# Attention exponentials over 1,536 columns, an early first head, and joined last stages

### Which function is being tuned?

```python
# 1: differential attention, 8 heads, each two softmaxes with q, k of 8 and v of 16 columns
q = (x @ Wq).reshape(b, n, 16, 8).transpose(0, 2, 1, 3) * 8 ** -0.5
k = (x @ Wk).reshape(b, n, 16, 8).transpose(0, 2, 1, 3)
v = (x @ Wv).reshape(b, n, 8, 16).transpose(0, 2, 1, 3)
attn = softmax(einsum('bhqd,bhkd->bhqk', q, k)).reshape(b, 8, 2, n, n)
lam = exp(sum(lq1 * lk1)) - exp(sum(lq2 * lk2)) + lam_init
o = einsum('bhqk,bhkd->bhqd', attn[:, :, 0] - lam * attn[:, :, 1], v)
o = ((o - mean(o)) * rsqrt(var(o) + 1e-5) * ln_g + ln_b).transpose(0, 2, 1, 3).reshape(b, n, e) @ Wo
# 2: feed-forward with ternary weights, 128 -> 512 -> 128, gelu between
h = gelu(ternary_linear(x, w_up)); y = ternary_linear(h, w_down)
# 3: similarity to 512 keys
s = clip(einsum('nh,ih->ni', l2(layernorm(x) * w + b), l2(k_weight)), -1 + 1e-6, 1 - 1e-6)
y = l2(einsum('ni,ih->nh', (1 - arccos(s) / pi) ** 9, q_weight)) + bias
# 4: 32 routed experts of width 64 (8 of them by groups) and a shared one of width 128
scores = sigmoid(x @ gate_w.T)               # weights w: the chosen 8 of 32, to sum 2.5
y = sum_e w[e] * ((silu(x @ Wg[e].T) * (x @ Wu[e].T)) @ Wd[e].T) + shared(x)
```

### What was edited?

In attention the exponentials take three blocks, 1,536 columns (two blocks in every eleventh), from two score buffers of three PSUM banks each; the bank of the totals goes, and the totals are written into the bank of the sums that they come from. The loops of TensorE and ScalarE are written out. Keys, queries and values of the first head are loaded in the block before, and the weights of the later layers after the second head's loads. The preparation of these weights on VectorE, so far in one piece between the two batches, is spread between half units of the second batch. The gate, the experts and the last normalisation become one block: the routing of the second half of the tokens is done between expert steps, the full float32 down products are replaced by split ones, the low part of the split is made by GpSimd, and every chunk is normalised and stored while the next ones are computed. What follows is the core of the diff.

```diff
-RING = 8
+WIDTHS = ([3] * 10 + [2]) * 2
+WIDE = 3
+BUFS = 2
+RING = 6
+LAG = 2
...
-        prob = sbt("prob", [P, RING, 1024], F32)
+        prob = sbt("prob", [P, RING, WIDE, 512], F32)
...
+        def load_q_rows(sp, b, h, qp):
+            for i in range(2):
+                load_rows(sp, Q, qts[:, qp, :], b, h, i, slice(qp * 1024, (qp + 1) * 1024), q_in[qp])
+
+        def load_q_shift(sp, b, h, qp, landed):
+            for i in range(2):
+                row = ROW * i + SH
+                sp.dma_start(qts[row:row + 3, qp, :],
+                             shift_dram[b, bass.ds(h, 1), i, :, qp * 1024:(qp + 1) * 1024]
+                             .rearrange("a j n -> (a j) n")).then_inc(landed, 16)
+
+        def load_k(sp, b, h, hp):
+            for i in range(2):
+                load_rows(sp, K, kts[:, hp, :], b, h, i, slice(0, N), k_in[hp])
+
+        def load_v(sp, b, h, hp):
+            for c in range(4):
+                sp.dma_start(vts[:, hp, 4 * c:4 * c + 4, 0:DV],
+                             V32[:, b * TB + 4 * c:b * TB + 4 * c + 4, bass.ds(h * DV, DV)]).then_inc(v_in[hp], 16)
...
+                    if c == NC // B - 1:
+                        for r in range(2):
+                            sp.wait_ge(q_stored[r], 16 * NC // (2 * B))
+                            sp.wait_ge(k_stored[r], 16 * NC // (2 * B))
+                        load_k(sp, 0, 0, 0)
+                    if c == NC // B:
+                        sp.wait_ge(qts_zero, 1)
+                        sp.wait_ge(pads_set, 16 * 3)
+                        load_q_rows(sp, 0, 0, 0)
+                        load_q_shift(sp, 0, 0, 0, q_in[0])
+                    if c == NC // B + 1:
+                        sp.wait_ge(vts_set, 1)
+                        sp.wait_ge(v_copied, NC // B)
+                        load_v(sp, 0, 0, 0)
+                    if c == NC // B + 2:
+                        load_q_rows(sp, 0, 0, 1)
+                        load_q_shift(sp, 0, 0, 1, q_in[1])
...
-            ps_s = pt("ps_s", [P, 4, 512], F32)
+            ps_s = pt("ps_s", [P, BUFS * WIDE, 512], F32)
             ps_o = pt("ps_o", [P, 2, 512], F32)
-            ps_t = pt("ps_t", [P, 512], F32)
...
+                load_head(0, 1, 1, 0)
+                sp.dma_start(w.wo[:], a["wo"]).then_inc(w_loaded, 16)
+                sp.dma_start(w.lng[:], a["lng"]).then_inc(w_loaded, 16)
+                sp.dma_start(w.lnb[:], a["lnb"]).then_inc(w_loaded, 16)
+                sp.dma_start(w.gw[:], a["gw"]).then_inc(w_loaded, 16)
+                for dst, n in ((w.w3, "w3"), (w.b3, "b3"), (w.bias3, "bias3"), (w.gbias, "gb")):
+                    sp.dma_start(dst[:], a[n].partition_broadcast(P)).then_inc(w_loaded, 16)
+                sp.dma_start(raw(0).rearrange("p k n -> p (k n)"), a["up"]).then_inc(w_loaded, 16)
+                for i, n in enumerate(("down", "kw", "qw")):
+                    sp.dma_start(raw(KF * (i + 1)), a[n]).then_inc(w_loaded, 16)
+                with sp.Fori(1, H // 2) as hh:
+                    for hp in range(2):
+                        load_head(0, 2 * hh + hp, hp, hh)
+                with sp.Fori(0, H // 2) as hh:
+                    for hp in range(2):
+                        load_head(1, 2 * hh + hp, hp, hh + H // 2)
...
+                def scores(n):
+
+                    U, g = n // GROUPS_U, n % GROUPS_U
+                    hd, qp, hp, buf = U // 2, U % 2, (U // 2) % 2, n % BUFS
+                    if g == 0:
+                        pe.wait_ge(q_in[qp], Q_LOADS * (hd + 1))
                         if qp == 0:
-                            pe.wait_ge(k_in[hp], K_LOADS * (m + 1))
-                    pe.wait_ge(exp_done[x % 2], ONE + U * GP + x // 2)
-                    for i in range(2):
+                            pe.wait_ge(k_in[hp], K_LOADS * (hd // 2 + 1))
+                    if n >= BUFS:
+                        pe.wait_ge(exp_done[buf], n // BUFS)
+                    for x in range(WIDTHS[g]):
+                        r, kt, i = (FIRST[g] + x) // 32, (FIRST[g] + x) // 2 % KT, (FIRST[g] + x) % 2
                         rows = slice(ROW * i, ROW * (i + 1))
-                        last = pe.matmul(ps_s[:, 2 * (x % 2) + i, :], kts[rows, hp, kt * P:(kt + 1) * P],
+                        last = pe.matmul(ps_s[:, buf * WIDE + x, :], kts[rows, hp, kt * P:(kt + 1) * P],
                                          qts[rows, qp, r * 512:(r + 1) * 512], start=True, stop=True)
-                    last.then_inc(scores_ready[x % 2], 1)
-
-                def values(m, v):
-
-                    (m, k), v = at(m, v // GP), v % GP
-                    U = 4 * m + k
-                    qp, hp = k % 2, k // 2
-                    r, kp, slot = v // KP, v % KP, v % (RING // 2)
-                    if v == 0 and qp == 0:
-                        pe.wait_ge(v_in[hp], V_LOADS * (m + 1))
+                    last.then_inc(scores_ready[buf], 1)
+
+                def values(v):
+
+                    U, r, kp = v // (2 * KP), v // KP % 2, v % KP
+                    qp, hp = U % 2, (U // 2) % 2
                     if kp == 0:
-                        pe.wait_ge(evac[r], ONE + U)
-                    pe.wait_ge(exp_done[1], ONE + U * GP + v + 1)
+                        if r == 0 and qp == 0:
+                            pe.wait_ge(v_in[hp], V_LOADS * (U // 4 + 1))
+                        pe.wait_ge(read[r], ONE + U)
...
-                LAG, T, SUPER, LAST = 2, 7, 4 * GP, B * NU // 4 - 1
-
-                def step(m, y, more=True):
-                    if more or y < SUPER:
-                        scores(m, 2 * y)
-                    if y >= LAG:
-                        values(m, y - LAG)
-                    if more or y < SUPER:
-                        scores(m, 2 * y + 1)
-                    for r, first in ((0, 11), (1, 19)):
-                        k, part = (y - first) // GP, (y - first) % GP
-                        if y >= first and part < 4 and (more or k < 4):
-                            totals(m, k, r, part)
+                def values_and_totals(v):
+                    if v < HALVES * KP:
+                        values(v)
+                    half, part = (v - KP - 1) // KP, (v - KP - 1) % KP
+                    if half >= 0 and part < 4:
+                        totals(half, part)
 
                 pe.wait_ge(from_one, 1)
-                for y in range(T):
-                    step(0, y)
-                with pe.Fori(0, LAST) as m:
-                    for y in range(T, SUPER + T):
-                        step(m, y)
-                for y in range(T, SUPER + LAG):
-                    step(LAST, y, more=False)
-                for part in range(4):
-                    totals(LAST, 3, 1, part)
+                v = 0
+                for n in range(B * NU * GROUPS_U):
+                    scores(n)
+                    while group_of(4 * v + 3)[0] <= n - LAG:
+                        values_and_totals(v)
+                        v += 1
+                while v < HALVES * KP + 5:
+                    values_and_totals(v)
+                    v += 1
...
-                def exps(U, x):
-                    act.wait_ge(scores_ready[x % 2], U * GP + x // 2 + 1)
-                    if x % 2 == 0:
-                        v = x // 2
-                        act.wait_ge(pv_done[v % (RING // 2)], ONE + U * (G // RING) + v // (RING // 2))
-                    act.activation(prob[:, x % RING, :],
-                                   ps_s[:, 2 * (x % 2):2 * (x % 2) + 2, :].rearrange("p a n -> p (a n)"),
-                                   ACT.Exp).then_inc(exp_done[x % 2], 1)
+                def exps(n):
+
+                    U, g, buf = n // GROUPS_U, n % GROUPS_U, n % BUFS
+                    if n >= RING:
+                        used = ((n - RING) // GROUPS_U * 64 + FIRST[(n - RING) % GROUPS_U] + WIDTHS[(n - RING) % GROUPS_U] - 1) // 4
+                        act.wait_ge(pv_done[used % 4], ONE + used // 4 + 1)
+                    act.wait_ge(scores_ready[buf], n // BUFS + 1)
+                    act.activation(prob[:, n % RING, 0:WIDTHS[g], :].rearrange("p a n -> p (a n)"),
+                                   ps_s[:, buf * WIDE:buf * WIDE + WIDTHS[g], :].rearrange("p a n -> p (a n)"),
+                                   ACT.Exp).then_inc(exp_done[buf], 1)
 
                 act.activation(lam4[:, 5:6], w.half_b[:], ACT.Exp)
                 act.wait_ge(from_one, 1)
-                with act.Fori(0, B * NU) as U:
-                    for x in range(G):
-                        exps(U, x)
+                for n in range(B * NU * GROUPS_U):
+                    exps(n)
...
+                with dve.Fori(0, H) as h:
+                    with dve.Fori(0, 2) as qp:
+                        for r in range(2):
+                            block_of(0, h, qp, r)
+                block_of(1, 0, 0, 0)
+                key_norms()
+                block_of(1, 0, 0, 1)
+                mean_sizes()
```

(198 more changed lines are left out.)

545 lines of the change are left out of this document (223 added, 322 removed).

### What does the profiler show before the change?

One profiled execution on the slowest core, in us unless ns is written; L12 is line 12 of the kernel. 1 busy time (PEld: TensorE's weight loads), 2 busy tenths in 40 slices (PEclk: granted clock), 3 DMA queues, 4 the chain that ended last, 5 costly groups with the idle time before them and its releaser, 6 DMA issues. The chain is left out here.

```text
span 1797.1 us, 27008 instructions
## 1 busy us (share of the span) xinstructions
PE 1469.0 (82%) x9075; PEld 541.2 (30%) x9075; DVE 734.0 (41%) x1865; ACT 1379.3 (77%) x1565; POOL 296.0 (16%) x338
## 2 busy tenths in 40 slices
PE   5459999999999979989999999566364637999994
PEld 3212222222222212222222222344133623444441
DVE  5401111111111131111111111376765676899896
ACT  2359999999989969999899999365389724555554
POOL 6400000000000000000000000366552512000001
PEclk8779999999999989999999999698677758999997
DMA  3410000000000000000000000100000008565541
GB/s 87 134 35 22 17 6 22 17 13 15 21 18 5 23 13 10 22 18 8 20 17 15 13 22 1 75 1 1 0 0 0 1 7 160 127 127 128 121 94 47
DMA packets 75726, 66.74 MB, mean 37 GB/s; under 512 B 38070, under 2 KB 53174, under 8 KB 75222
## 3 DMA queue, kind: packets, MB, share of 16 engines
q1 hardware_dynamic: 74892, 64.78, 15.1%
q10 hardware_dynamic: 720, 0.30, 0.1%
HBM read 53.62 MB, written 9.31 MB: 35 GB/s over the span
## 5 line engine op out<-in xcount | busy, mean ns | idle before, releaser
L789 ACT ACTIVATE prob<-ps_s 128x1024 f32<-128x1024 f32 x1024 | 976.3, 1023 | 64.3 <-PE ps_s L716 54.0
L733 PE MATMUL ps_o<-prob,vts 128*32 128x512 f32 x4096 | 554.7, 614 | 0.1
L716 PE MATMUL ps_s<-qts,kts 64*128 64x512 bf16 x2048 | 402.6, 392 | 82.5 <-ACT prob L789 31.5
L716 PEld LDWEIGHTS ps_s<-qts,kts 64*128 64x128 bf16 x2048 | 97.5, 93 | 604.1 <-ACT prob L789 531.9
L813 DVE RECIPROCAL rec<-ps_t 128x8 f32<-128x8 f32 x64 | 13.3, 208 | 602.8 <-PE ps_t L750 602.8
L906 POOL TENSOR_TENSOR ors<-ovar,minus_half 128x4 f32<-128x4 f32 x64 | 64.6, 1010 | 979.7 <-DVE ovar L833 979.7
L1978 ACT ACTIVATE silu<-p_g,g_scale 128x512 f32<-128x512 f32 x136 | 93.4, 686 | 109.5 <-PE p_g L1909 109.5
L733 PEld LDWEIGHTS ps_o<-prob,vts 128*32 128x32 f32 x4096 | 81.1, 108 | 123.2 <-issue 122.1
L750 PE MATMUL ps_t<-sel_sb,stack 128*128 128x34 f32 x512 | 104.9, 289 | 10.6 <-DVE stack L805 10.6
L2010 DVE TENSOR_TENSOR sw<-silu,wb 128x512 f32<-128x512 f32 x128 | 88.1, 688 | 39.0 <-ACT silu L1978 22.6
L805 DVE COPY stack<-ps_o 128x512 f32<-128x512 f32 x64 | 44.3, 692 | 140.6 <-PE ps_o L733 140.0
(11 more groups left out here) (301 smaller groups left out, 1646.1 us busy)
## 6 DMA issues: line engine op xcount, KB each, us to landing
wb<-w_by_expert SPq DMA_DIRECT2D x64, 512.0 KB, 8.1
q_by_part<-q_parts SPq DMA_DIRECT2D x8, 384.0 KB, 2.6
k_by_part<-k_parts SPq DMA_DIRECT2D x8, 384.0 KB, 2.6
qts<-q_by_part SPq DMA_DIRECT2D x64, 48.0 KB
kts<-k_by_part SPq DMA_DIRECT2D x32, 96.0 KB
xs<-in_x SPq DMA_DIRECT2D x8, 256.0 KB, 6.6
qts<-q_by_part SPq DMA_DIRECT2D x64, 32.0 KB
kts<-k_by_part SPq DMA_DIRECT2D x32, 64.0 KB
```

The costliest lines, as they stand in the source:

```text
L716: last = pe.matmul(ps_s[:, 2 * (x % 2) + i, :], kts[rows, hp, kt * P:(kt + 1) * P], qts[rows, qp, r * 512:(r + 1) * 512], start=True, stop ...
L733: mm = pe.matmul(ps_o[VW * j:VW * (j + 1), r, :], vts[:, hp, kt, :], prob[:, 2 * slot + j // 2, 512 * i:512 * (i + 1)], start=(kp == 0), s ...
L789: act.activation(prob[:, x % RING, :], ps_s[:, 2 * (x % 2):2 * (x % 2) + 2, :].rearrange("p a n -> p (a n)"), ACT.Exp).then_inc(exp_done[x ...
```

### How long did it take before?

| | before |
|---|---|
| time, median of 3 runs | 1800.15 us (1797.87 to 1800.58) |
| the profiled execution: time / span | 1798.86 us / 1797.1 us |
| mean granted TensorE clock | 0.911 |
| busy: TensorE / ScalarE / VectorE / GpSimd | 1469.0 / 1379.3 / 734.0 / 296.0 us |
| 300 to 600 us (attention): TensorE, ScalarE busy | 282.5 and 288.1 us, clock 0.98 |
| 1440 to 1740 us (mostly experts): TensorE, VectorE busy | 263.1 and 253.9 us, clock 0.92 |
| 1500 to 1600 us: expert steps on ScalarE | 50, clock 1.00 |
| 1440 to 1480 us: TensorE, VectorE busy | 12.2 and 32.9 us, clock 0.54 |
| last normalisation and stores | about 1773 us to the end |

### Did it help?

New time over old: 0.960, so faster.

The changed kernel takes 1726.34 us (1723.76 to 1727.15, four runs) against 1799.01 us; the ratio is 0.960, 95% interval 0.958 to 0.961: 72.7 us faster. The profiled execution took 1726.9 us, its span 1725.1 us, at a mean granted clock of 0.93 instead of 0.911.

What follows compares the result with a forecast made beforehand. ScalarE's exponentials pace attention, TensorE almost level and next; TensorE limits the expert loop. 1800 - 24 + 6 - 20 - 10 - 16 - 8 - 14 = 1714, with fewer issue gaps 1711 us, 8 times in 10 between 1685 and 1745.

Steps and rivals of the forecast that it cites:

- the width: Attention: 640 exponentials of about 1,393 ns and 64 of 953 ns, 952 us in all on ScalarE, only 24 us less.
- a fuller TensorE: Attention: TensorE 97% full falls behind in every stretch at half clock, so 6 us is taken off the gain.
- TensorE as the next limit: Attention: two score pairs, one values step and its share of totals take 1.81 us, against 1.86 us of exponentials.
- longer stretches at half clock: Slower case: 70 more TensorE steps at 3.6 us, not 1.81, rest of gain lost: about 1825 us; chance of slower 0.03.
- Splitting the weight preparation: Attention: weight preparation on VectorE held the chain for 9.7 us; splitting it removes about that, 10 us in the sum.
- written-out loops: Unrolled loops lose a few issue gaps, taking the forecast from 1714 to 1711 us.
- The early first head: Start of attention: first score product waited 23.6 us for the keys; about 20 us goes with the early load.
- Start and end of the joined stages: Before the experts, routing and four of eight turned chunks leave the path, 16 us; final normalisation shrinks to one chunk, 14 us.
- The expert loop: TensorE is the limit at 2.03 us a step; all-split products and subtraction on GpSimd save perhaps 8 us.

### Why was the prediction right, and which term was off?

**The main cause.** Most of the 72.7 us is the width of the exponentials. ScalarE sets the pace of attention, and each exponential costs it about 105 ns beside its columns (33.6 us of busy time between 1,024 and 704 of them, over the same columns). With the exponentials alone put back to two blocks, and everything else left as changed, the kernel took 1766.5 us, 40 us more than the changed one at 1726.3 us. The forecast gave the width 24 us, less 6 for a fuller TensorE. It had the mechanism, and was low on both: it took 953 ns for a back-to-back exponential of 1,024 columns and the slope between single durations of 1,023 and 1,902 ns, which made the three-block one 1,393 ns; the busy time gives 1,381 (945.3 us less 64 of 956 ns, over 640). That is 8 of the missing 10 us; the 1,902 ns came from another function that reads SBUF, not PSUM. And against two-block exponentials in the same kernel ScalarE's idle time fell, from 44.2 to 38.2 us, instead of rising.

The Trainium skill, page "Perfetto Trace Analysis", section "Optimizing Scalar/DVE Operations", gives ScalarE an overhead of about 51 ns per instruction on PSUM and about 93 ns on SBUF. The exponential reads PSUM and writes SBUF, a case that the section does not set apart. By these figures 320 fewer would save, as an estimate, 16 or 30 us; the traces have 33.6, and the measurement decides.

**TensorE as the next limit: seen, but without the price.** The forecast put TensorE at 1.81 us per four blocks against ScalarE's 1.86, and feared longer stretches at half clock, up to a time of 1825 us. A third score product without a partner makes three cost 0.53 us where 0.48 was assumed, so four blocks take TensorE about 1.87 us (0.71 of scores, 0.99 of values, 0.17 of totals), level with ScalarE's 1.84: TensorE was busy 194.8 of 200 us. The clock did the opposite of what was feared: 1.00 in that window, from 400 to 600 us, against 0.98 before. It is 1.00 with two-block exponentials and all else as changed too, with TensorE busy 186.9 us, so the width is not what raised it; which part of the rest did was not tried. Before the change a wait of 9.7 us for VectorE had left the window of 640 to 660 us at 0.74; that wait is gone, and with it the lower level of the clock in the middle of attention. The 1825 us do not follow from their own terms: 70 steps at 1.8 us more are 125 us, which on the forecast of 1711 make 1836 with the rest of the gain kept. Attention also ended near 1138 us and not at 1158, which no term of the sum uses.

**Splitting the weight preparation: a smaller gain than its wait.** The forecast took 10 us for it and 3 for written-out loops. The wait is gone, yet with two-block exponentials, written-out loops and the split preparation together, attention ran only 2.2 us shorter from its first exponential to its last than before (1020.3 against 1022.5 us). Small waits of ScalarE for TensorE, 0.26 us each, took up the rest. Which part of the new order makes them stays open.

**The early first head: half early load, most of the rest the queue.** The forecast took 20 us of a 23.6 us wait for the keys; the first exponential came 14.3 us earlier. With the first head loaded late again it came at 98.8 us, against 92.0 with the early load and 106.3 before. So 6.8 us belongs to the early load. Of the other 7.5 us, about 5 come from the later layers' weights, which had stood ahead of the first head in SyncE's queue (its first load went out at 90.7 us, and without them at 84.7), 1.0 from the block ahead, which ended earlier, and 1.5 are not explained. The forecast saw the wait and not what the loads do where they now stand: they share SyncE's queue with the stores of the projected parts, and ScalarE waits for these. The changed kernel's timeline of that block:

```profile
80.72 0.60 ACT L444 ACTIVATE q_parts<-pb_q 128x512 bf16<-128x512 f32 x1 [2.90 <-DMA k_by_part<-k_parts]
80.94 4.09 SPq L319 DMA_DIRECT2D qts<-q_by_part  x6
```

The last instruction of the block came at 86.6 us instead of 81.1 without the early loads, so of the 12.3 us that they save behind it 5.5 are paid before it.

**Start and end of the joined stages: right.** From the second sigmoid of the gate to the first product with the expert weights 17.7 us went (forecast 16), and behind the last one 13.3 us (forecast 14).

**The expert loop: the term that failed.** The forecast said that TensorE limits the loop and that split products and GpSimd's subtraction save 8 us. It took 14.3 us more, 284.3 instead of 270.0 us, so this one term was 22 us off, more than the 17 us by which the whole sum was too good (89 us forecast, 72 measured in the spans); attention's better result gave some back. The first half of the reasoning holds. Before the change TensorE was busy in all 34.3 us of a steady chunk, and its timeline there gives the terms: nine half-precision products of 0.215 us in a step, or six and a float32 one in four of 17 steps, and four small products that turn a finished chunk:

```profile
1572.20 0.60 PE L1929 MATMUL p_t<-ident_sb,fT 128*128 128x128 f32 x4
1572.64 0.38 PE L1907 MATMUL p_g<-o_n,wg_h 128*128 128x512 f16 x1
...
1573.93 1.02 PE L1917 MATMUL p_f<-hT,wd 128*128 128x512 f32 x2
1574.79 0.38 PE L1907 MATMUL p_g<-o_n,wg_h 128*128 128x512 f16 x1
```

The float32 product takes 0.86 us where three half-precision ones take 0.65, so 13 steps of 1.94 us, four of 2.15 and 0.44 us of turning make 34.3. All-split steps make 33.4 by the same count, 0.9 us less: 7 us over eight chunks, near the forecast's 8. A steady chunk after the change takes 34.9 all the same. What failed is the silence about VectorE. The change puts two more jobs on it between the steps, and they cost more than the products give:

- the routing of the second half of the tokens. It made the first two chunks 39.9 and 38.4 us, and VectorE was busy 38.2 of the first one's 39.9 us. With this routing moved ahead of the loop, into the 15.6 us in which VectorE waited for the broadcast weights, the kernel took 1718.8 us, 7.5 us less than as changed, and the loop 275.0 us, 9.3 us less;
- the normalisation of the chunk before, about 1.5 us in each of seven chunks (34.9 against 33.4). This is read from the traces; no run left the normalisation out. Much of it is GpSimd: a VectorE instruction with both operands in SBUF that starts during one of GpSimd's gets going only when that is over. In the timeline of the changed kernel (start us, us, engine, line, op):

```profile
1627.60 1.15 POOL L2137 TENSOR_TENSOR d_all<-s_sb,d_all 128x512 f16<-128x512 f32 x1 [0.57 <-ACT d_all L1703]
1627.68 1.62 DVE L2012 TENSOR_TENSOR s_sb<-s_sb,d_all 128x512 f32<-128x512 f32 x1
...
1630.12 0.62 ACT L1703 CAST d_all<-s_sb 128x512 f16<-128x512 f32 x1 [1.16 <-DVE s_sb L2018]
...
1633.59 2.26 POOL L2137 TENSOR_TENSOR d_all<-s_sb,d_all 128x512 f16<-128x512 f32 x2
1633.65 1.11 DVE L1952 SCALAR_TENSOR_TENSOR tmp<-mean,rstd 128x4 f32<-128x4 f32 x1
...
1634.80 1.08 DVE L1953 TENSOR_TENSOR tmp<-tmp,m 128x4 f32<-128x4 f32 x1
...
1637.32 0.39 PE L1548 MATMUL py_w<-o_n,wu_h 128*128 128x512 f16 x1 [1.05 <-DVE s_sb L2018]
```

VectorE's product of 0.69 us takes 1.62, and ScalarE's copy to half precision behind it waits 1.16 us; TensorE has enough in hand to go on. Six microseconds later it has not: two of the normalisation's 128x4 instructions take 1.11 and 1.08 us beside two subtractions, and TensorE stands 1.05 us for VectorE, all of its idle time in the chunk. The Trainium skill, page "SBUF — State Buffer", section "SBUF: two separate sides", has this as an exclusive lock on a port pair: a VectorE instruction with two SBUF inputs and a GpSimd instruction that reads SBUF cannot use it together, and the one that starts first holds it for its whole length. The trace agrees: a 128x4 addition took 1,078 ns when it started during a subtraction, and 163 ns once these were off GpSimd.

The 9.3 us of the routing and seven times 1.5 us, less the 7 us saved, are 13 of the 14.3 us. The turned weights of the second half of the tokens, which also moved into the loop, come on top with about 0.7 us.

Moving the subtraction off VectorE was right all the same. With all 17 subtractions of a chunk put back on VectorE, a steady chunk took 37.5 us instead of 34.9 and the kernel 1749.8 us, 23 us more.

**Luck in the sum.** The total came out 17 us from the forecast because larger errors cancelled: the width gave 40 us where the forecast had 18 (24 less 6), while the expert loop was 22 us worse, the split preparation and the written-out loops 11 us and the first head 6 us.

### What carries over to other kernels?

Where an engine sets the pace and runs back to back, take the cost per instruction from busy time over count at two widths, not from the duration of one alone, and look at what the wider shape does to the pairing of the engine that feeds it. Work that goes "between the steps" of a loop has to be set against the slack of its own engine, not of the one that limits the loop: here VectorE had half a microsecond a step (1.94 us of TensorE less 1.45 of its own), so 8 us in a chunk of 17, the routing brought 14 us to the first chunk alone (38.2 us busy, 24.1 with the routing moved ahead), and a wait of 15.6 us just ahead of the loop was the free place for it. A wait that disappears is worth only what the next engine in line leaves of it.

### What did the runs show of the hardware?

- Two score products on the two 64-row halves of the array start 0.32 us apart as a pair, and three take 0.53 us: the odd one costs 0.21 us.
- TensorE held a granted clock of 1.00 (the upper level, 2.4 GHz) when busy 194.8 of 200 us and also when busy 186.9 (two-block exponentials, loops written out), where 189.3 of 200 before the change had 0.98: the busy time of the window does not order them. The window behind the stall of 9.7 us had 0.74, which mixes the two levels.
- One float32 product of 512 columns took 0.86 us from start to start, three half-precision ones 0.65 us, both at clock 1.00.
- VectorE's product of two SBUF operands took up to 1.67 us beside GpSimd instead of 0.68. Where at least 0.2 us of GpSimd's subtraction was left at its start, it ended 0.55 us behind the subtraction's end. The one with a PSUM operand stayed at 0.75 us throughout (737 to 752 ns over 136 of them).
